# Two passes instead of three for the attention scores of a two-layer network, with the order of four engines rewritten around them

**Trace summary.** One profiled execution on the slowest core, in us unless ns is written; L12 is line 12 of the kernel. 1 busy time (PEld: TensorE's weight loads), 2 busy tenths in 40 slices (PEclk: granted clock), 3 DMA queues, 4 the chain that ended last, 5 costly groups with the idle time before them and its releaser, 6 DMA issues. The chain is left out here.

```text
span 1480.9 us, 25069 instructions
## 1 busy us (share of the span) xinstructions
PE 1352.9 (91%) x8742; PEld 1139.1 (77%) x8743; DVE 920.3 (62%) x1712; ACT 760.9 (51%) x1544; POOL 445.0 (30%) x450
## 2 busy tenths in 40 slices
PE   8999699888998789999999999798999899858998
PEld 3555366577975489999999999677788688638997
DVE  5977699765657843453343343386777777555676
ACT  4587867454222266555545555544555565234553
POOL 0000599420000261481090120024211200044885
PEclk9998899999998789999999999898999999978999
DMA  6000000100000131021010000050000000634550
GB/s 241 1 0 8 8 0 2 49 9 1 1 1 1 53 119 57 20 94 57 0 57 0 0 0 0 29 143 1 1 1 1 1 1 1 213 124 124 203 182 18
DMA packets 22894, 67.41 MB, mean 46 GB/s; under 512 B 4260, under 2 KB 8756, under 8 KB 18211
## 3 DMA queue, kind: packets, MB, share of 16 engines
q1 hardware_dynamic: 20514, 60.41, 11.8%
q0 software_dynamic: 2304, 6.03, 1.1%
HBM read 52.51 MB, written 14.19 MB: 45 GB/s over the span
## 5 line engine op out<-in xcount | busy, mean ns | idle before, releaser
L1886 DVE TENSOR_TENSOR ehidl<-hT,ehidh 128x512 fp32r<-128x512 f32 x148 | 132.7, 905 | 140.5 <-ACT ehidh L1869 139.8
L1863 ACT ACTIVATE hT<-ps,eb 128x256 f32<-128x256 f32 x296 | 124.4, 472 | 165.0 <-PE ps L1694 165.0
L2396 ACT ACTIVATE pr<-ps,nmax 128x256 f32<-128x256 f32 (+7 forms) x128 | 94.0, 739 | 103.0 <-DVE nmax L2426 102.9
L1694 PE MATMUL ps<-kh,qz 128*128 128x512 f32 (+3 forms) x384 | 125.1, 380 | 5.8 <-DVE maskb L2410 3.6
L1893 DVE SCALAR_TENSOR_TENSOR X<-ps,wE,X 128x256 f32 x74 | 35.9, 485 | 111.3 <-PE ps L1694 101.8
L1869 ACT CAST ehidh<-hT 128x512 fp32r<-128x512 f32 x148 | 91.9, 621 | 4.7
L2426 DVE TENSOR_REDUCE nmax<-ps 128x1 f32<-128x256 f32 (+7 forms) x128 | 91.1, 749 | 1.2 <-PE ps L2336 0.6
L1694 PEld LDWEIGHTS ps<-kh,qz 128*128 128x128 f32 x384 | 76.2, 199 | 15.8 <-ACT pr L2396 4.8
L1694 PE MATMUL ps<-hTh,ew_0h 128*128 x288 | 82.1, 285 | 5.4 <-issue 5.4
L1694 PE MATMUL ps<-hTh,ew_1h 128*128 x304 | 85.4, 281 | 0.0
L1694 PE MATMUL ps<-ew_1h,ehidh 128*128 128x256 f32 x304 | 85.0, 280 | 0.4 <-POOL ew_1l L1806 0.4
(11 more groups left out here) (546 smaller groups left out, 4218.8 us busy)
## 6 DMA issues: line engine op xcount, KB each, us to landing
ew1s<-in_ew_dram SPq DMA_DIRECT2D x8, 1024.0 KB, 4.7
ew2s<-in_ew_dram SPq DMA_DIRECT2D x8, 1024.0 KB, 6.7
fw1s<-in_fw_dram SPq DMA_DIRECT2D x8, 1024.0 KB, 7.7
fw2s<-in_fw_dram SPq DMA_DIRECT2D x8, 1024.0 KB, 9.5
slot_rows<-fill SPq DMA_DIRECT2D x1, 5140.0 KB, 21.0
xr<-slot_rows SPq DMA_DIRECT2D x8, 514.0 KB, 4.2
xT<-in_xT_dram SPq DMA_DIRECT2D x4, 512.0 KB, 7.3
X<-in_x_dram SPq DMA_DIRECT2D x1, 2048.0 KB, 18.1
```

The costliest lines, as they stand in the source:

```text
L1694: last = nc.tensor.matmul(out, lhs[a], rhs[b], start=(start and n == 0), stop=(stop and n == 2), **kw)
L1863: nc.scalar.activation(hid[:, f, :], ps[:, f // 2, (f % 2) * JOB:(f % 2 + 1) * JOB], ACT.Gelu, bias=b1[q][:, f:f + 1]).then_inc(k.e_act, 1)
L1886: nc.vector.tensor_tensor(lo[:, f, :], hid[:, f, :], hi[:, f, :], ALU.subtract).then_inc(k.e_lo, 1)
L2396: nc.scalar.activation(pr[:, n % 3, u, 0:wide], half(n, u, wide), ACT.Exp, bias=nmax[:, n % 2, u:u + 1], accum_out=sums[:, u, n:n + 1]).th ...
```

**Timings so far.**

| | before |
|---|---|
| median of 3 runs (lowest, highest) | 1484.72 us (1484.04 to 1485.09) |
| profiled execution: its time, its span | 1482.76 us, 1480.9 us |
| busy over the span: PE, PEld, DVE, ACT, POOL | 91%, 77%, 62%, 51%, 30% |
| mean granted TensorE clock | 0.951 |
| laplace_phase | 948 to 1012.5 us of the span |
| attention_phase | 1012.5 to 1260 us of the span |

**Task.**

```
lap_x = y[..., l] - 2.0 * y + y[..., r];  lap_y likewise along the rows     # reflected edges
du = zX * lap_x + zY * lap_y + zR * y * (1.0 - y)
q, k = du @ Wq.T, du @ Wk.T         # 8 heads of 32;   v = du @ Wv.T: 4 heads of 64
w = softmax(q * 32 ** -0.5 @ k.T + causal)
attn = (w[head 2h] - lambda * w[head 2h + 1]) @ v[head h]
```

**Patch.** Scores. The keys are no longer kept once as `kh` but twice, `kp[0]` and `kp[1]`. ScalarE writes the high keys to both. SP then copies, with DMA inside SBUF, the low keys of each band into the neighbouring band of one of them (`partner_rows`, four transfers for each window), so that `kp[s % 2]` holds the high keys of band s in band s and their low keys in band s ^ 1. The high queries are likewise put into the neighbouring band of `qz` (`partner_queries`, four transfers for each tile), where zeros stood. One matmul then gives high by high and high by low, and a second, with the low queries, the rest.

```diff
+def partner_queries(sp, k, i):
+    for s in range(4):
+        sp.dma_start(k.qz[band(s ^ 1), i % QZ, 0, :, s, :].bitcast(F32),
+                     k.qh[band(s), :, i * P:(i + 1) * P].bitcast(F32)).then_inc(k.s_qz[i % QZ], 16)
...
         def _(sp):                                     # laplace_phase
+            def partner_rows(w):
+                sp.wait_ge(k.l_kl, EB * (w + 1))
+                for s in range(4):
+                    sp.dma_start(k.kp[s % 2][band(s ^ 1), :, window(w)].bitcast(F32),
+                                 k.kl[band(s), :, window(w)].bitcast(F32)).then_inc(k.s_kp[w], 16)
...
+            partner_rows(0)
+            partner_rows(1)
+            partner_rows(2)
+            sp.wait_ge(k.l_zero, 2 * QZ)
+            sp.wait_ge(k.l_q, EB)
+            for i in range(QZ):
+                partner_queries(sp, k, i)
+            partner_rows(3)
...
-                nc.scalar.copy(k.kh[:, f, window(w)], ps[:, bank(w, f), :]).then_inc(k.l_k, 1)
+                nc.scalar.copy(k.kp[0][:, f, window(w)], ps[:, bank(w, f), :])
+                nc.scalar.copy(k.kp[1][:, f, window(w)], ps[:, bank(w, f), :]).then_inc(k.l_k, 1)
...
                 if s == 0:                             # scores, attention_phase
                     pe.wait_ge(k.a_qz, i + 1)
+                    pe.wait_ge(k.s_qz[i % QZ], 16 * 4 * (i // QZ + 1))
+                    if i % 4 == 0:
+                        pe.wait_ge(k.s_kp[i // 4], 16 * 4)
                 for at in range(0, wide, W):
                     to = min(at + W, wide)
-                    product3(nc, out[:, at:to], qs, [x[:, f, keys + at:keys + to] for x in (k.kh, k.kl)], True,
-                             to < wide, skip_group_check=True)
+                    for part, q in enumerate(qs):
+                        nc.tensor.matmul(out[:, at:to], q, k.kp[s % 2][:, f, keys + at:keys + to], start=(part == 0),
+                                         stop=(part == 1 and to < wide), skip_group_check=True)
...
+        @block.sync
+        def _(sp):
+            for i in range(QZ, NT):
+                sp.wait_ge(k.a_qk, 2 * HEADS * (i - QZ + 1))
+                partner_queries(sp, k, i)
```

```diff
-            for n in range(UNITS + 2):                 # PE
-                if n >= 2:
-                    turn(n - 2)
+            for n in range(UNITS + 3):
                 if n < UNITS:
                     scores(n, 0)
                     scores(n, 1)
-                if n >= 2:
-                    product(n - 2)
+                if 2 <= n < UNITS + 2:
+                    turn(n - 2)
+                if n >= 3:
+                    product(n - 3)
...
             for n in range(UNITS + 2):                 # ACT
-                if n >= 2:
-                    turn(n - 2)
                 if n < UNITS:
                     exponentials(n, 0)
                     exponentials(n, 1)
+                if n >= 2:
+                    turn(n - 2)
...
             for n in range(UNITS):                     # DVE
+                if n % HEADS == 0 and n >= 2 * HEADS:
+                    collect(n // HEADS - 2)
+                largest(n, 0)
+                largest(n, 1)
                 if n:
                     difference(n - 1)
-                largest(n, 0)
-                largest(n, 1)
-                if n % HEADS == 2 and n > 2:
-                    collect(n // HEADS - 1)
             difference(UNITS - 1)
+            collect(NT - 2)
             collect(NT - 1)
```

```diff
-            high_weight(0)                             # ACT, the head of its list
+            operator()
             stream(0, 0)
             high(0, 0)
             stream(0, 1)
...
-            low_weight(0)                              # POOL
-            low_weight(2)
-            low_weight(1)
             clear(0)
```

More of the change, by code:

```diff
@@ L1906, in sb @@
             return ctx.enter_context(nc.sbuf_tensor(name, shape, dt))
+        k.wq, k.wk, k.wv = (sb(name, [P, EB, E]) for name in ("wq", "wk", "wv"))
         lap = sb("lapr", [P, EB * E], F32R)
@@ L2212, in _ @@
             differences(0, 1)
+            low_derivative(0, 0)
+            low_weight(0)
             low(1, 0)
             growth(1)
+            low_derivative(0, 1)
             low(1, 1)
-            low_derivative(0, 0)
-            low_derivative(0, 1)
             neighbours(1)
+            differences(1, 0)
+            differences(1, 1)
+            low(2, 0)
+            low(2, 1)
             low_keys(0, 0)
[L2220 to L2227, removed]
+            low_weight(2)
             low_derivative(1, 0)
             low_derivative(1, 1)
+            low_weight(1)
+            low_keys(0, 1)
+            growth(2)
+            low(3, 0)
             neighbours(2)
+            differences(2, 0)
             low_keys(1, 0)
-            differences(2, 0)
+            differences(2, 1)
+            low(3, 1)
+            low_derivative(2, 0)
+            low_keys(1, 1)
+            low_derivative(2, 1)
             growth(3)
[L2234 to L2237, removed]
+            low_queries(0, 0)
             neighbours(3)
@@ L2263, in place_queries @@
         for s in range(4):
[L2264 to L2265 removed]
+            last = nc.gpsimd.tensor_copy(k.qz[band(s), i % QZ, n, :, s, :], part[band(s), :, i * P:(i + 1) * P])
     last.then_inc(k.a_qz, 1)
@@ L2280, in sb @@
             return ctx.enter_context(nc.sbuf_tensor(name, shape, dt))
-        pr = sb("pr", [P, 3, 2, T])
+        own = sb("pr", [P, 2, 2, T])
+        pr = [own[:, 0, :, :], own[:, 1, :, :], k.hT[:, :, T:2 * T]]
         dT = k.hT[:, :, 0:T].rearrange("p q (j t) -> p q j t", t=P)
@@ L3112, in network @@
         k.s_xr = [nc.alloc_semaphore(f"s_xr{q}") for q in range(RINGX)]
+        k.s_kp = [nc.alloc_semaphore(f"s_kp{w}") for w in range(NW)]
+        k.s_qz = [nc.alloc_semaphore(f"s_qz{q}") for q in range(QZ)]
         with ExitStack() as layer1:
@@ L3125, in network @@
                 k.hT = inner("hT1", [P, EB, N])
-                k.wq, k.wk, k.wv = (inner(n, [P, EB, E]) for n in ("wq", "wk", "wv"))
-                k.qh, k.ql, k.kh, k.kl = (inner(n, [P, EB, N], F32R) for n in ("qh", "ql", "kh", "kl"))
+                k.qh, k.ql, k.kl = (inner(n, [P, EB, N], F32R) for n in ("qh", "ql", "kl"))
+                k.kp = [inner(f"kp{q}", [P, EB, N], F32R) for q in range(2)]
                 k.qz = inner("qz", [P, QZ, 2, EB, 4, P], F32R)
```

114 lines of the change are left out of this document (57 added, 57 removed).

**Outcome.** New time over old: 0.9721, so faster.

The changed kernel takes 1444.64 us (median of 4 runs, 1442.32 to 1446.59), against 1484.9 of the kernel before in the same job (1484.04 to 1487.03). The ratio is 0.9721, 95% interval 0.9707 to 0.9735. The forecast was 1449.0 in a range of 1441 to 1469. The profiled executions compare as 1480.9 to 1441.6 us of span, 39.3 us less.

The account below looks back on a forecast made before the run. From c = 4 on, TensorE's work and VectorE's ring were taken as level limits in attention, below it the ring alone. Attention 21.6 + 16.6 - 7.5 = 31 us plus laplace_phase 5, off 1484.7, gave 1449 us, range 1441 to 1469.

Parts of the forecast that it names:

- The ring, and VectorE's waits gone: Attention: difference, both maxima, second exponential, next difference, 4.77 us at 896 keys; new order cuts it, ending VectorE's 46.4 us waits.
- c = 4 to 7, TensorE bound, 21.6 us in both batches: Attention's four wider tiles: with two passes TensorE sets 64.0 us a batch against 74.8, saving 10.8 a batch.
- c = 0 to 3, VectorE's waits, 16.6 us in both: Attention's four narrower tiles: VectorE's waits go, 8.3 us a batch, with only 1.0 of 2.5 counted in c = 0.
- Taken off: collect 3, drain 1.5, short waits 3: Attention, 7.5 us subtracted: collect delaying maxima, a longer drain at the end, and short waits that couldn't be placed.
- laplace_phase, 5 us: First keys 6 us earlier, 1 off for VectorE's fuller list, last low derivative earlier alike; gain 5, bounds 0 to 8.
- The signs: Expected in the trace: exponential wait under 8 us, scores 0.94 us apart at 896 keys, first keys at about 963.
- those that were to mean "wrong": TensorE waiting for exponentials from c = 4, DMA waits on qz, clock 0.5 beyond c = 1, or laplace_phase unshortened.
- The clock: Rival, 10%: in attention, c = 1 and 2 also run at the lower clock, 20 us back, 1469.
- That the order gives nothing: Rival, 9%: in attention only the passes in c = 4 to 7 count, 20 us, no laplace gain: 1464.
- More removed than counted: Rival, 4%: VectorE bounds all attention tiles, 46 us less 3, plus 7: 1435.
- Late transfers: Rival, 3%, slower: TensorE waits for queries' transfers in 13 attention tiles if landing exceeds 14 us; 1514 at 19 us.
- The rule: Skill rule: highest busy share first, naming TensorE in attention (86% against 80% at c = 7); removed passes give 34 us.

Follow-up runs that it names:

- e1: The changed kernel with the three loops of attention_phase back in their old order; 1483.75 us, ratio 0.9982 to the kernel before.
- e12: The changed kernel with the partner transfers of each tile from the fourth on issued one tile later; 1445.83 us, ratio 0.9736 to the kernel before.
- e5: The changed kernel with the first weight's cast put back at the head of ScalarE's list in laplace_phase; 1447.67 us, ratio 0.9748 to the kernel before.
- e2: The kernel before with only the three loops of attention_phase in the new order, still three passes; 1466.24 us, ratio 0.9876.
- e10: The changed kernel with collect behind the two maxima of a tile's first unit, not ahead; 1442.74 us, ratio 0.9701 to the kernel before.
- e11: The changed kernel with the edits of e7, e8 and e10 together; 1439.97 us, ratio 0.9684 to the kernel before.
- e4: The kernel before with only the new lists of laplace_phase, low weights on VectorE among them; 1481.55 us, ratio 0.997.
- e8: The changed kernel with GpSimd clearing all three qz buffers before it waits for the derivatives; 1443.13 us, ratio 0.9702 to the kernel before.
- e6: The changed kernel with the three low-weight subtractions moved from VectorE back to GpSimd; 1446.73 us, ratio 0.9729 to the kernel before.
- r1: The changed kernel run once more, unedited, as reference; 1443.99 us, ratio 0.9704 to the kernel before.
- e7: The changed kernel with VectorE's second low derivative of window 0 ahead of two pieces of window 1's work; 1439.57 us, ratio 0.9694 to the kernel before.
- e3: The kernel before with only VectorE's attention loop in the new order, TensorE and ScalarE keeping theirs; 1561.44 us, ratio 1.0501.

**Why the prediction was right.**

*The ring, and VectorE's waits gone.* Right, and e1 shows it from the other side: passes without the order leave the period at 4.77 us.

*c = 4 to 7, TensorE bound, 21.6 us in both batches.* The first batch's four tiles take 64.45 us where the sum had 64.0, and save 10.4; the second's save 12.0, so 22.4 in both. By tiles it was 14.8, 14.7, 16.4 and 18.6 for 13.2, 14.8, 17.2 and 18.8. The excess of c = 4 is the clock (e12 and e5: 13.2 without the dip); c = 6 was counted 0.8 too long. The size was right and the name only in part: at c = 7 TensorE is the limit, at c = 5 and 6 VectorE lies level with it (waits above), as the sum's own numbers had it at c = 4 (13.05 beside 13.2). A unit at 1024 keys: scores 1.05 each as said, transposes 0.88 for 0.80.

*c = 0 to 3, VectorE's waits, 16.6 us in both.* Measured: 9.5 in the first batch, 6.8 in the second, 16.3. That the total is so close is partly luck. c = 0 of the first batch runs at the lower level as said (0.50 in its stretch), yet it gave 3.0 us instead of the 1.0 counted, and c = 0 of the second batch got 0.8 longer (9.8 to 10.6; 11.3 in e1 and 11.1 in e2), which the sum did not have; why was not tested.

*Taken off: collect 3, drain 1.5, short waits 3.* This is the part of the sum that was off: 7.5 us were taken away and 2.0 were lost, so attention gained 22.4 + 16.3 - 2.0 = 36.7 us for 31. The 2.0 are the drain (5.97 to 7.93), near its term. e10 and e11 give the collect term as nothing on the whole. For the 3 us of short waits there was no row, and nothing is left over that they would have to explain.

*laplace_phase, 5 us.* Its start was right, its size not, and the gain came another way: 3.1 us (e4 gives it alone, 3.2). The first keys stood at 962.04, where 963 was forecast. But the last low derivatives came 0.8 us earlier in the phase, not some 5, and GpSimd's clears and casts ended the phase, as the prediction named them next in line. It took their 16.5 us over as they were; 2.3 of them were the wait for queries, and that went. That GpSimd was the end e8 shows. What holds the last derivatives was not isolated: the prediction's guess is VectorE's fuller list, but e6, which takes the three subtractions out of it, is no shorter (TensorE waits 6.7 us for a weight there).

*The signs.* Most that were named came: VectorE's wait gone, starts of scores 0.94 us apart at 896 keys, the last difference 7.9 us ahead of the phase's end. Two of those that were to mean "wrong" came as well, both small: TensorE waits for exponentials at the head of c = 4 to 6 (1.34, 1.10 and 0.57 us in the first batch), and the clock falls to 0.50 for part of c = 2.

*The rivals.* The clock: right in kind, and small. In c = 2 of the profile it was 0.68, and in c = 1 of the second batch 0.67 (0.94 before), near what this rival said, and it dipped where the rival did not look, in c = 4. There PE first waits 1.34 us for exponentials, since the score buffers go from two for each u to one, and the stretch from 1048 to 1051 us is granted 0.54:

```profile
1048.00:1051.00 3.00, 3.00 (x17) 2.81 (x16) 2.32 (x6) 1.92 (x4) 0.00 (x0) 0.54 0.00 0
```

By e12 and e5 the dips in c = 2 and c = 4 cost 1.0 and 1.6 us, and c = 1 of the second batch takes 8.49 us at 0.67 as at 0.80: not 20. The falls lasted for part of a tile, where the rival had whole tiles at the lower level.

That the order gives nothing is refuted by e2 (18.4 us). (Its sum takes 2.8 us for c = 4, where its own scaling by keys gives 2.35; that moves it by 1 us.) More removed than counted is what happened in attention, by 5.7 us. Its mechanism, VectorE as the bound in all tiles, holds from c = 1 to 3 and nearly to c = 6, and not at c = 7. Late transfers: the rows give 1.9 us for 32 KB against the 14 us of slack, and in e12 no tile waited for one.

*The rule.* The Trainium skill, Perfetto Trace Analysis (Identifying the Most-Contended Engine), takes the engine with the highest occupancy first. Here that named TensorE, and the 34 us worked out beside it are as near to the measured 36.7 as the sum's 31: the number doesn't tell the two apart, the experiments do. By e1, TensorE's lighter load alone gave attention nothing; by e2, it was the limit once the ring was cut. The highest busy share belonged to an engine that was one of two equal limits, and could not be read as the only one.

**What to carry to other kernels.**

When two limits lie on each other, a ring of waits and an engine without gaps, each edit alone shows less than its part (here 18 and 0) and both together far more than their sum (37); read the ring's period from one unit's timeline and the engine's own from starts of its instructions, and forecast from the larger of what remains. A reordering has to be made on all engines of the ring at once: on one alone it cost 5%. A term for waits that no row shows is better kept in the range than in the sum.

**What the runs showed of the hardware.**

The clock differs between executions of one and the same attention_phase: c = 2 and c = 4 dip in the profiles of the change, r1 and e7 and not in those of e5 and e12, whose attention is 2.0 to 2.5 us shorter (e6 has both dips, e8 the first alone), so an edit of attention can't be judged by one profile below that. What decides the dip was not found. In e3 a pass of 512 keys takes 0.42 us from start to start in a stretch granted 0.50, where the earlier trace rows has 0.23:

```profile
1120.68 0.63 PE L1694 MATMUL ps<-kl,qz 128*128 128x512 f32 x1
1121.10 0.95 PE L1694 MATMUL ps<-kh,qz 128*128 128x512 f32 x2
```

That stretch comes after a wait of PE of 1.30 us, shown with e3. The falls in c = 2 and c = 4 of the change come after waits of 1.57 and 1.34 us, and in e5 and e12 waits of the same lengths at the same places (1.57 and 1.33) are followed by a clock of 1.00: such a wait alone doesn't decide it.

The Trainium skill, TensorE: Matmul & The Clock Gate (Why this matters for your kernels), says that idle gaps of TensorE between bursts of matmuls put the clock back to half rate. The trace agrees for the pause ahead of attention, 4.40 us in the change, after which c = 0 is granted 0.50. The gaps of e3, c = 2 and c = 4 are shorter than those that its row is about, so it neither foretells nor excludes what happened there.
